# A four-layer graph network on one core: gathers and scatters written out, chunk waits two back, logits reduced over 65 columns, 32 gathers moved from the table stage

### What does this kernel compute?

```python
h = relu(_layernorm(x)); x = x + _L0_gnn_ref(h, edge_index)     # std of h[src] by dst
h = relu(_layernorm(x)); x = x + _L1_gnn_ref(h, edge_index, edge_attr_64, ...)
h = relu(_layernorm(x)); x = x + _L2_gnn_ref(h, src, dst, edge_weight, 50000)
h = relu(_layernorm(x)); x = x + _L3_gnn_ref(h, src, dst, W, b)

# L1, the logits; each node has a self loop besides its edges
xl = (x @ Wl + bl).reshape(n, H, C); xr = (x @ Wr + br).reshape(n, H, C)
m = jax.nn.leaky_relu(xl[src2] + xr[dst2] + em, NEG_SLOPE)
logits = jnp.einsum('ehc,hc->eh', m, att)

# L2: gathered = value[:, None] * x[col]; y = segment_sum(gathered, row, 50000), row = src
# L3
msgs = jnp.take(feats * norm_src[:, None], src, axis=0)
agg = jax.ops.segment_sum(msgs, dst, num_segments=n) * norm_dst[:, None]
out = jax.nn.relu(agg @ W + b)
```

### Which lines change?

- The last three stages issue their 200 transfers in straight code, with the index taken from the column where it lies; index copies and their semaphores are gone.
- Sums by source: ScalarE waits for the scatters of all chunks but the last one before its own, and the square root of the next chunk's norm comes in the middle of a chunk.
- Adding rows: rows are gathered straight into `XS`; the two-chunk ring and VectorE's copy out of it are gone. The wait for the chunk two back stays.
- Logits: `Y` has 65 columns for each head, the last of which takes the linear part, and one reduction writes `LG`; `red` and the addition are gone.
- The table stage gathers 112 tiles of `XS`, the dense stage 88.

```diff
@@ -471,7 +471,7 @@
...

-        XS_EARLY, XS_DENSE = 144, 56
+        XS_EARLY, XS_DENSE = 112, 88
         XD_DENSE, XD_FIRST = 56, 128
@@ -1415,8 +1415,7 @@
...
                     DT = sb_in(st, "l1c_DT", [P, 2, B4, P])
-                    Y = sb_in(st, "l1c_Y", [P, 2, 2, HC])
-                    red = sb_in(st, "l1c_red", [P, B4, 2, H])
+                    Y = sb_in(st, "l1c_Y", [P, 2, 2, H, W1])
                     s4 = sb_in(st, "l1c_s4", [P, 4, 2 * B4])
@@ -1429,8 +1428,9 @@
...
                     s_y1 = sem("l1c_loop_relu"); s_yp = sem("l1c_loop_weighted"); s_lin = sem("l1c_linear")
-                    s_red = sem("l1c_reduced"); s_lg = sem("l1c_logits")
+                    s_red = sem("l1c_reduced")
                     PER = 4
+                    by_head = lambda a: a.rearrange("p (h d) -> p h d", d=D)

@@ -1524,19 +1524,9 @@
...
                                 eng.wait_ge(s_y0, m + 3)
-                                if j == 0 and not first_turn(n):
-                                    eng.wait_ge(s_lg, n)
-                                eng.tensor_reduce(red[:, j, :, :].rearrange("p k h -> p (k h)"),
-                                                  Y[:, j % 2].rearrange("p k (h d) -> p (k h) d", d=D),
-                                                  AX.X, ALU.add).then_inc(s_red, 1)
-
-                            def summed(eng, n):
-
-                                t_ = bass.ds(n * B4, B4)
-                                eng.wait_ge(s_lin, n * B4 + B4 + 2)
-                                eng.wait_ge(s_red, n * B4 + B4 + 2)
-                                eng.tensor_tensor(LG[:, :, t_, :], LG[:, :, t_, :],
-                                                  red[:, :, :, :].rearrange("p j k h -> p k j h"), ALU.add).then_inc(s_lg, 1)
+                                eng.wait_ge(s_lin, m + 3)
+                                eng.tensor_reduce(LG[:, :, bass.ds(m, 1), :].rearrange("p k a h -> p k (a h)"),
+                                                  Y[:, j % 2], AX.X, ALU.add).then_inc(s_red, 1)

@@ -1545,13 +1535,12 @@
...
                                     eng.wait_ge(s_red, m + 1)
-                                    eng.scalar_tensor_tensor(Y[:, j % 2, 0, :], pY[:, j % 2, 0, 0:HC], 0.0,
-                                                             attB[:, :], ALU.max, ALU.mult).then_inc(s_y0, 1)
+                                    eng.scalar_tensor_tensor(Y[:, j % 2, 0, :, 0:D], by_head(pY[:, j % 2, 0, 0:HC]), 0.0,
+                                                             by_head(attB[:, :]), ALU.max, ALU.mult).then_inc(s_y0, 1)
                                     if j:
...
                                         reduced(eng, n - 1, B4 - 1)
-                                        summed(eng, n - 1)
                                     if second:
@@ -1562,7 +1551,6 @@
...
                             reduced(dve, TN - 1, B4 - 1)
-                            summed(dve, TN - 1)

@@ -1637,8 +1625,8 @@
...
                                     pool.wait_ge(s_y1, n * B4 + j + 3)
-                                    y = Y[:, j % 2, 1, :]
-                                    pool.tensor_tensor(y, y, attB[:, :], ALU.mult).then_inc(s_yp, 1)
+                                    y = Y[:, j % 2, 1, :, 0:D]
+                                    pool.tensor_tensor(y, y, by_head(attB[:, :]), ALU.mult).then_inc(s_yp, 1)

@@ -1681,9 +1669,9 @@
...
                                 eng.wait_ge(s_red, m + 1)
-                                eng.activation(Y[:, j % 2, 1, :], pY[:, j % 2, 1, 0:HC], ACT.Relu).then_inc(s_y1, 1)
+                                eng.activation(Y[:, j % 2, 1, :, 0:D], by_head(pY[:, j % 2, 1, 0:HC]), ACT.Relu).then_inc(s_y1, 1)
                                 eng.wait_ge(s_y0, m + 3)
-                                eng.activation(LG[:, :, bass.ds(m, 1), :].rearrange("p k a h -> p k (a h)"),
+                                eng.activation(Y[:, j % 2, :, :, D],
                                                pY[:, j % 2, :, HC:HL], ACT.Copy).then_inc(s_lin, 1)
@@ -2148,10 +2136,9 @@
...
                 R = sb_in(st, "l2a_R", [P, 2, G, D])
-                idx = sb_in(st, "l2a_idx", [P, 2, G], i32)
                 pS = ps_in(st, "l2a_pS", [P, 4, 512])
                 s_sr = [sem(f"l2a_src{u}") for u in range(2)]; s_sf = sem("l2a_sfree"); s_m = sem("l2a_m")
-                s_d = sem("l2a_summed"); s_i = sem("l2a_idx"); s_go = sem("l2a_row"); s_r = sem("l2a_sent")
+                s_d = sem("l2a_summed"); s_go = sem("l2a_row"); s_r = sem("l2a_sent")
                 s_y = [sem(f"l2a_added{k}") for k in range(2)]
@@ -2211,31 +2198,26 @@
...
                             c = i * 2 + u
-                            norm_act(eng, nm, w=c)
                             for k in range(2):
-                                wait_past(eng, s_y[k], i * (16 * G))
+                                wait_past(eng, s_y[k], (c - 1) * (8 * G))
                             for j in range(G):
...
                                 eng.activation(R[:, u, j, :], pS[:, j % 4, 0:D], ACT.Copy).then_inc(s_go, 1)
+                                if j == G // 2 and not (isinstance(c, int) and c == NCH - 1):
+                                    norm_act(eng, nm, w=c + 1)
+                        norm_act(act, nm, w=0)
                         chunks(body)(act)
...
                     def _(pool):
-                        def body(eng, i, u):
-                            c = i * 2 + u
-                            for k in range(2):
-                                wait_past(eng, s_y[k], i * (16 * G))
-                            eng.tensor_copy(idx[:, u, :], idY[:, bass.ds(c * G, G)]).then_inc(s_i, 1)
-                            eng.wait_ge(s_i, c + 1)
-                            for j in range(G):
-
-                                wait_past(eng, s_y[j % 2], c * (8 * G) + j // 2 * 16)
-                                eng.wait_ge(s_go, c * G + j + 1)
-                                eng.sem_inc(s_r, 1)
-                                eng.indirect_dma_start(
-                                    out=TT, out_offset=bass.IndirectOffsetOnAxis(ap=idx[:, u, j:j + 1], axis=0),
-                                    in_=R[:, u, j, :], in_offset=None, compute_op=ALU.add).then_inc(s_y[j % 2], 16)
-                        chunks(body)(pool)
+                        for t_ in range(NT):
+                            c, j = t_ // G, t_ % G
+                            wait_past(pool, s_y[j % 2], t_ // 2 * 16)
+                            pool.wait_ge(s_go, t_ + 1)
+                            pool.sem_inc(s_r, 1)
+                            pool.indirect_dma_start(
+                                out=TT, out_offset=bass.IndirectOffsetOnAxis(ap=idY[:, t_:t_ + 1], axis=0),
+                                in_=R[:, c % 2, j, :], in_offset=None, compute_op=ALU.add).then_inc(s_y[j % 2], 16)
                         for k in range(2):
@@ -2263,48 +2245,40 @@
...
             with st:
-                ring = sb_in(st, "l3a_ring", [P, 2, G, D])
-                idx = sb_in(st, "l3a_idx", [P, 2, G], i32)
                 O = sb_in(st, "l3a_O", [P, 2, 2 * G, D])
...
                 s_rows = [sem(f"l3a_rows{u}") for u in range(2)]
-                s_free = sem("l3a_free"); s_i = sem("l3a_idx"); s_go = sem("l3a_go")
+                s_taken = sem("l3a_taken")
                 s_ol = [sem(f"l3a_nodes{u}") for u in range(2)]
...
                         last_row = pool.to_reg(N + ER - 1)
-                        def body(eng, i, u):
-                            c = i * 2 + u
-                            eng.wait_ge(s_free, c + 1)
-                            eng.tensor_copy(idx[:, u, :], gI[:, bass.ds(c * G, G)]).then_inc(s_i, 1)
-                            eng.wait_ge(s_i, c + 1)
-                            eng.sem_inc(s_go, 1)
-                            for j in range(G):
-                                eng.indirect_dma_start(
-                                    out=ring[:, u, j, :], out_offset=None, in_=TT,
-                                    in_offset=bass.IndirectOffsetOnAxis(ap=idx[:, u, j:j + 1], axis=0),
-                                    bounds_check=last_row, oob_is_err=False).then_inc(s_rows[u], 16)
-                        chunks(body)(pool)
+                        for t_ in range(NT):
+                            c = t_ // G
+                            if t_ % G == 0 and c >= 2:
+                                pool.wait_ge(s_taken, c - 1)
+                            pool.indirect_dma_start(
+                                out=XS[:, t_, :], out_offset=None, in_=TT,
+                                in_offset=bass.IndirectOffsetOnAxis(ap=gI[:, t_:t_ + 1], axis=0),
+                                bounds_check=last_row, oob_is_err=False).then_inc(s_rows[c % 2], 16)

...
                         step = Steps(dve, "l3a_dve")
-                        dve.sem_inc(s_free, 2)
```

(35 more changed lines are left out.)

### What does the profiler show before the change?

One profiled execution on the slowest core, in us unless ns is written; L12 is line 12 of the kernel. 1 busy time (PEld: TensorE's weight loads), 2 busy tenths in 40 slices (PEclk: granted clock), 3 DMA queues, 4 the chain that ended last, 5 costly groups with the idle time before them and its releaser, 6 DMA issues. The chain is left out here.

```text
span 3772.6 us, 51935 instructions
## 1 busy us (share of the span) xinstructions
PE 2188.4 (58%) x12923; PEld 1603.1 (42%) x12923; DVE 2462.1 (65%) x5101; ACT 872.2 (23%) x2257; POOL 2129.4 (56%) x1922
## 2 busy tenths in 40 slices
PE   2665778746744468888802886875444431114774
PEld 1223555534544345555502786654334331113452
DVE  7995888886767369888835996897434324553221
ACT  0003444421100135555500443332111100000000
POOL 4887777766500057778601664011666767773776
PEclk9998999957955679999956998898555555556887
DMA  1002222312355411111121000222333323333221
GB/s 25 17 16 50 55 66 69 73 31 78 100 166 184 89 38 30 30 30 27 24 34 34 1 1 8 83 78 65 48 36 47 36 30 95 106 108 77 88 77 53
DMA packets 161629, 216.79 MB, mean 57 GB/s; under 512 B 88246, under 2 KB 103290, under 8 KB 161315
## 3 DMA queue, kind: packets, MB, share of 16 engines
q1 hardware_dynamic: 83342, 168.39, 14.8%
q0 software_dynamic: 68544, 33.77, 7.2%
q10 hardware_dynamic: 9684, 13.97, 1.0%
HBM read 164.63 MB, written 57.42 MB: 59 GB/s over the span
## 5 line engine op out<-in xcount | busy, mean ns | idle before, releaser
L1625 POOL DMA_INDIRECT XS<-T,riI x200 | 224.0, 1120 | 324.6 <-POOLq L86 288.2
L2235 POOL DMA_INDIRECT TT<-l2a_R,l2a_idx x200 | 321.3, 1607 | 130.2 <-issue 51.8
L1957 POOL TENSOR_TENSOR l1e_Gd<-XS,LG 128x320 f32 (+1 forms) x200 | 171.9, 880 | 270.7 <-POOLq L1949 166.0
L480 POOL DMA_INDIRECT XS<-in_x_dram,srcG x200 | 274.8, 1374 | 68.3 <-issue 68.3
L480 POOL DMA_INDIRECT XD<-in_x_dram,dstG x200 | 228.0, 1140 | 96.8 <-issue 60.3
L2468 POOL DMA_INDIRECT out_dram<-l3c_R,l3c_idx x200 | 208.8, 1044 | 95.1 <-issue 55.2
L2286 POOL DMA_INDIRECT l3a_ring<-TT,l3a_idx x200 | 219.7, 1098 | 75.6 <-issue 55.2
L480 POOL DMA_INDIRECT RO<-RT,srcG x200 | 219.3, 1097 | 69.2 <-issue 63.5
L1641 POOL TENSOR_TENSOR l1c_Y<-l1c_Y,attB 128x320 f32<-128x320 f32 x200 | 197.3, 987 | 88.1 <-ACT l1c_Y L1684 85.2
L612 PE MATMUL dn_blank<-ones 128*128 128x512 bf16 x798 | 203.1, 387 | 27.1 <-PEq L86 27.1
L908 PE MATMUL l3a_en_ps<-M,l3a_en_sfl 128*2 (+1 forms) x400 | 46.6, 309 | 294.4 <-DVEq L2311 294.4
(11 more groups left out here) (454 smaller groups left out, 6362.1 us busy)
## 6 DMA issues: line engine op xcount, KB each, us to landing
l0e_S<-srcP SPq DMA_DIRECT2D x25, 576.0 KB
l0c_s_S<-dstP SPq DMA_DIRECT2D x25, 512.0 KB
l0e_s_S<-dstP SPq DMA_DIRECT2D x25, 512.0 KB
l1c_S<-dstP SPq DMA_DIRECT2D x50, 256.0 KB
l1g_S<-dstP SPq DMA_DIRECT2D x25, 512.0 KB, 3.6
l2a_S<-srcP SPq DMA_DIRECT2D x25, 512.0 KB
l3c_s_S<-dstP SPq DMA_DIRECT2D x25, 512.0 KB
M<-in_x_dram SPq DMA_DIRECT2D x25, 448.0 KB
```

The source lines that it names most:

```text
L480: pool.indirect_dma_start(out=to[:, t_, :], out_offset=None, in_=table, in_offset=bass.IndirectOffsetOnAxis(ap=index[:, t_:t_ + 1], axis=0 ...
L1625: pool.indirect_dma_start(out=XS[:, t_, :], out_offset=None, in_=T1, in_offset=bass.IndirectOffsetOnAxis(ap=riI[:, t_:t_ + 1], axis=0), bo ...
L1957: last = eng.tensor_tensor(Gd[:, hf % 2, j, :, :], XS[:, bass.ds(t_, 1), :].broadcast_to([P, H, D]), LG[:, 1, bass.ds(t_, 1), :].rearrange ...
L2235: eng.indirect_dma_start(out=TT, out_offset=bass.IndirectOffsetOnAxis(ap=idx[:, u, j:j + 1], axis=0), in_=R[:, u, j, :], in_offset=None, c ...
```

### What were the times without the change?

| | |
|---|---|
| time, median of 3 (lowest to highest) | 3793.2 us (3789.05 to 3794.05) |
| the profiled execution | 3774.3 us, span 3772.6 us |
| busy PE, DVE, ACT, POOL | 2188, 2462, 872, 2129 us |

### What did the forecast say?

The prediction took GpSimd, issuing indirect transfers one by one, to bound four of five changed stages, with logits shared. Its terms, 17 - 20 - 38 - 24 - 20 = -85 us, led from 3793.2 to 3708 us, range 3675 to 3745.

### What happened to the run time?

Change in run time: -2.4%.

| | before | after |
|---|---|---|
| time, median of 4 (lowest to highest) | 3791.1 us (3787.8 to 3794.1) | 3696.3 us (3691.4 to 3703.1) |
| the profiled execution, span | 3772.6 us | 3701.4 us |

The two medians lie 94.8 us apart. The ratio of the times, by which this text goes, is estimated at 0.9763, 95% interval 0.9746 to 0.978, or 90 us less (83 to 96). The two profiled executions lie 71 us apart; which stages these 71 us come from is read first.

What follows compares the result with a forecast made beforehand.

Steps and rivals of the forecast that it cites:

- GpSimd bounding four of five changed stages: Whole kernel: GpSimd bounds four of the five changed stages, issuing 200 indirect transfers in each; only logits is shared.
- the forecast's own sum for it: Dense stage before: GpSimd ended at 757.6 us, SyncE's last store came seven us later; 32 more gathers cost 45 us.
- Sums by source, forecast 38 us: Scatter sums: scatters span 468 us, 2.34 us each; at 2.15 us, 200 take 430, about 38 us less.
- a spacing of about 2.15 us: Scatter sums: spacing within a chunk is 2.05 to 2.24 us, left in place by the pair of semaphores.
- Last layer, forecast 20 us: Last layer: index copies cost 5 us busy and 21 idle, against 7 us of ordinary issue gaps; 20 us less.
- Adding rows, forecast 24 us: Adding rows: a chunk takes 12.1 us, eight gathers 11.1; index copies and the ring copy go, 24 us less.
- a spacing of 1.39 us for the gathers: Adding rows: eight gathers at 1.39 us each make 11.1 us of a 12.1 us chunk.
- Tables and dense stage, forecast 17 us slower: Tables end about 19 us sooner; the dense stage, ended by GpSimd, about 36 us later; net 17 us slower.
- the forecast's spacing: Dense stage: GpSimd's gathers 1.42 us apart, from (757.6 - 313.0) / 312, so 32 more cost 45 us.
- Logits, forecast 20 us: Logits: dropping 50 additions frees some 43 us of VectorE, less 2 for 650 columns; waiting may pass on; 20 us less.
- The forecast's 1.2 us of free time for GpSimd in a turn: Logits: GpSimd has only about 1.2 us free in each 10.6 us turn.

### Why was the prediction right, and which terms were off?

The main cause: GpSimd issues the indirect transfers of the last three stages one by one and sets their length, and the change takes out what stood between two of them. That is 32 us in the sums by source (measured with that part alone, 0.9914 of before) and 40 us in the adding of rows and the last layer together (0.9894 alone). The logits stage adds 18 us (0.9953 alone), and the moved gathers cost 19 (1.0051 alone).

The forecast was 85 us less; the whole change measured 90 (83 to 96). That the two lie so close is in part luck: stage by stage the profiled pair gives 77 us for the changed stages, and the parts alone give 71. The forecast opened with GpSimd bounding four of five changed stages with 200 transfers each. That fits the last three only: the tables issued 144 and the dense stage 312, and before the change the dense stage ended with VectorE's work and the stores, as the forecast's own sum for it has it.

- **Sums by source, forecast 38 us.** The stage's stretch fell by 37.4 us (488.3 to 450.9) in the profiled pair, and by the timing of that part alone 32 us went. The reading was that scatters keep a spacing of about 2.15 us, set by the wait for the scatter two before, and that all above it is waiting at the edges of chunks. After the change they start 2.16 us apart on average, from 2641.1 to 3070.2 us over 199 steps, against 2.34 before. Nearly all of it came from the 24 edges, whose mean spacing fell from 3.62 to 2.11 us; within a chunk it was 2.17 and is 2.16. With only the waits moved to the chunk two back and the copies kept, 23 us went: the wait for whole chunks to land was the larger share. That the wait for the scatter two before is what holds the 2.16 us was not tried. The steady spacing after, GpSimd's timeline, across the edge of a chunk (start, duration, instruction):

```profile
2707.81 1.56 POOL L2218 DMA_INDIRECT TT<-l2a_R,idY  x1 [1.03 <-DMA TT<-l2a_R,idY]
2709.67 1.56 POOL L2218 DMA_INDIRECT TT<-l2a_R,idY  x1 [0.30 <-issue]
2711.90 1.56 POOL L2218 DMA_INDIRECT TT<-l2a_R,idY  x1 [0.68 <-issue]
2713.76 1.56 POOL L2218 DMA_INDIRECT TT<-l2a_R,idY  x1 [0.30 <-issue]
2715.83 1.56 POOL L2218 DMA_INDIRECT TT<-l2a_R,idY  x1 [0.51 <-ACT l2a_R L2205]
```

No gap stands out at an edge now. ScalarE still waits 225 us for landings in this stage, more than before (198), yet the edges, where these waits lie, are no longer than the other steps.

- **Last layer, forecast 20 us.** 20.2 us in the profiled pair. An index copy and the wait for it had stood on the chain that ended last, once in each chunk. The terms of the forecast (5 us busy, 21 idle, less 7 of ordinary gaps) make 19, not 20.

- **Adding rows, forecast 24 us.** 20.2 us. The forecast kept a spacing of 1.39 us for the gathers; it was 1.44 (3082.3 to 3369.3 us over 199), mostly because the gathers themselves grew from 1098 to 1131 ns. That is 10 us over 200 gathers; some 5 of them came back, because a chunk before took 12.3 us on average (3113.5 to 3420.0 us over 199 steps) and not 12.1. The traces point to a reason for the longer gathers. Beside one VectorE operation, an addition over 1024 columns that takes 1.23 us, GpSimd's instructions are longer. Before, 9 of the index copies began just after it and took 0.93 to 1.26 us where most took 0.2, and 21 gathers ran beside it at a mean of 1.35 us. After, 33 gathers ran beside it at 1.40, against 1.01 with nothing of VectorE's beside them. So part of the copies' waiting seems to have passed to the gathers, but no run tried it. Nor was the copy out of the ring tried by itself; GpSimd had sat idle only 0.1 us ahead of 22 of the index copies, so it had hardly waited for the ring.

- **Tables and dense stage, forecast 17 us slower.** 22 us slower in the profiled pair (-18.6 + 40.7), 19 when tried alone. The step was right that the dense stage would pass from VectorE's work and the stores to GpSimd's issue, seen in VectorE's 45.3 us of idle time at its end. Its size was short by 5 us. GpSimd needed 493.5 us for its 344 gathers where the forecast's spacing gives 490: its issue has three pauses of 3.2 to 5.4 us, 13 us together, where the 312 gathers of before had two, 8 us together. Another 1 us is the end of the stage, 3.1 us from the last gather to the next stage. What makes the pauses was not tried; three stand in the run of the moved gathers alone too.

- **Logits, forecast 20 us.** 22 us in the profiled pair, 18 alone. The forecast took the 0.89 us of an addition of 40 columns for waiting, since the shortest took 0.20, and doubted that the waiting would vanish. It did not: of 72 us freed on VectorE in the steady part, 49 came back in two later operations. That part of the mechanism was right. The size was a choice about halfway between 41 us and nothing, not a sum, so that it came out so near is luck. The forecast's 1.2 us of free time for GpSimd in a turn was low: over the 46 steady turns it sat idle 100 us, or 2.2 us a turn. The timeline after shows one of the two operations:

```profile
1507.19 0.82 POOL L1629 TENSOR_TENSOR l1c_Y<-l1c_Y,attB 128x320 f32<-128x320 f32 x1
1507.32 1.25 DVE L1494 TENSOR_TENSOR l1c_S<-l1c_S,dstF 128x512 f32<-128x512 f32 x1
```

GpSimd's multiplication ends at 1508.01 and VectorE's operation at 1508.57, 0.56 us later; its own work is 0.68 us. With GpSimd's multiplication cut to one head of five (the others left unweighted), in one execution, the operation took 0.68 us again and the stage 45 us less.

The other operation, the maximum with 0 and the scaling of the normalized rows, shows that the wait goes both ways. Before (VectorE starts first, and GpSimd and then the reduction wait):

```profile
1507.79 0.69 DVE L1519 SCALAR_TENSOR_TENSOR l1c_AB<-l1c_AB,l1c_s 128x512 f32<-128x512 f32 x1
1507.82 1.38 POOL L1641 TENSOR_TENSOR l1c_Y<-l1c_Y,attB 128x320 f32<-128x320 f32 x1 [0.27 <-ACT l1c_Y L1684]
...
1509.33 0.82 DVE L1529 TENSOR_REDUCE l1c_red<-l1c_Y 128x10 f32<-128x640 f32 x1 [0.44 <-POOL l1c_Y L1641]
```

After (GpSimd starts first, and VectorE waits):

```profile
1504.92 0.78 POOL L1629 TENSOR_TENSOR l1c_Y<-l1c_Y,attB 128x320 f32<-128x320 f32 x1 [0.33 <-ACT l1c_Y L1672]
1505.01 1.24 DVE L1519 SCALAR_TENSOR_TENSOR l1c_AB<-l1c_AB,l1c_s 128x512 f32<-128x512 f32 x1
```

Before, VectorE was first in 47 of 48 such meetings and took 0.69 us; after, GpSimd was first in 45 of 48 and VectorE took 1.24. So this operation's growth (23 us) stands against the reduction's idle time that went (17 us): it is the same wait on the other engine. The Trainium skill, SBUF — State Buffer, section "SBUF: two separate sides", describes such an exclusion: GpSimd and a VectorE operation with two SBUF inputs share one pair of ports, which one of them holds for its whole instruction. The traces agree: the operations that wait (0.20 to 0.89, 0.68 to 1.24 and 0.71 to 1.22 us) have two SBUF inputs, while the reduction (one input, 0.82 us) and the weighting out of PSUM (0.48 us) keep their length though they often run beside the multiplication. A fourth kind with two SBUF inputs, the centring of the rows, kept its 0.42 us; only 1 of 96 of these met a multiplication, and that one took 0.97 us before and 0.90 after.

**What stays open.** The four parts, each tried alone, make 71 us together (ratio 0.981), as the profiled pair does, while the whole change was timed at 90 (0.9763, up to 0.978). The kernel before itself took 3791 us beside the whole change and 3776 to 3778 us beside the parts, and what made these 14 us was not found. The profiled execution of the kernel before took 3774.3 us, 17 us below that 3791 and near the times beside the parts, so most of the gap between 90 and 71 us lies in the time of the kernel before. The four intervals, taken as independent, combine to about 0.0036 either way around 0.981, which just touches 0.978. The whole and the parts were not timed side by side, so whether the parts are worth more together stays open. In the profiled pair the untouched stages are 6 us longer after, so the changed ones account for 77 us there.

### What carries over to other kernels?

Where one engine issues a long row of transfers one by one, find the spacing within a run of them and count everything above it at the edges (copies of indices, waits for whole chunks to land). That count is about the gain: here it gave 82 us over three stages, and 78 came in the profiled pair, 72 by the parts alone. Before moving such work to a neighbouring stage, compare the ends of all engines there; with 7 us between GpSimd and the last store, 32 gathers of 1.4 us could only make that stage longer. And where an operation is long because it waits for another engine, taking it away hands its wait to the next one of its kind, so count only its own length and the idle time before it (here 46 times 0.20 us of 0.89, and 12 us: 21 us, where 23 were left). This rests on the one case.

### What did the runs show of the hardware?

- A VectorE operation that waits for GpSimd shows no idle time in the trace, only a longer duration: 678 ns became 1241 and 707 became 1218, on the same shapes.
- GpSimd's instruction waits in the same way when VectorE's started first: 47 multiplications before the change took about 1.38 us, each beside VectorE's scaling, against a median of 870 ns.
- GpSimd's multiplication over 5 x 64 columns took 870 ns (median) where it wrote and read 320 columns in a row, and 804 ns where each head of `Y` had 65. Its mean fell further, from 987 to 816 ns, because most of the waits of the point above went. What the shorter multiplication gave of the logits stage's gain was not separated.
- The copy of eight index columns took 0.2 us by itself, 0.78 us where its record starts before that of the scatter ahead of it has ended, and 0.93 to 1.26 us beside VectorE's addition of 1024 columns. The next transfer began 0.8 to 1.0 us behind it against 0.30 us behind another transfer.
- A gather issued while VectorE built the tables mostly took 1.85 us and started 2.15 us after the one before it; with VectorE idle it was 1.00 and 1.30 us. A busy VectorE is not enough: in the dense stage, where it worked 392 of 456 us, the median was 1.00 us too. The Trainium skill, SBUF — State Buffer, section "SBUF: two separate sides", says that GpSimd writes the descriptors of its transfers itself and is locked out of the shared ports by some VectorE operations; the longer gathers agree, but which operations do it was not tried here.
